# Layer 0 and both expert stages of a two-layer transformer: a 128 + 64 split of the up projection, a finer first stage and one-hot rows built on three engines

**Trace summary.** The page is one execution under the profiler, slowest core; times in us unless marked ns, Lnnn a source line. Parts: engine busy times, 40 slices in busy tenths (PEclk is TensorE's granted clock), DMA queues, the critical chain, the costliest instruction groups (busy, mean ns, idle before and its releaser), DMA issues.

```text
span 652.8 us, 11232 instructions
## 1 busy us (share of the span) xinstructions
PE 443.5 (68%) x3713; PEld 402.8 (62%) x3713; DVE 317.0 (49%) x1086; ACT 209.3 (32%) x481; POOL 205.3 (31%) x184
## 2 busy tenths in 40 slices
PE   5799142312541226999999943999998734989993
PEld 5655131211441225999999942999987633889993
DVE  1746899986758682222222216365543652222221
ACT  0036365554000002544544510333331001444541
POOL 0126433310100084455554322634411103333311
PEclk9989555555555555999999985979855655999997
DMA  8600000000110062888888423000000236699470
GB/s 276 170 0 1 0 2 1 1 2 1 60 52 1 15 145 62 201 207 222 217 224 204 98 35 101 2 1 3 2 1 1 84 73 178 166 285 271 118 216 18
DMA packets 37314, 60.63 MB, mean 93 GB/s; under 512 B 11598, under 2 KB 28350, under 8 KB 37022
## 3 DMA queue, kind: packets, MB, share of 16 engines
q1 hardware_dynamic: 30382, 49.86, 27.1%
q0 software_dynamic: 6896, 10.31, 7.8%
HBM read 51.30 MB, written 8.85 MB: 92 GB/s over the span
## 4 chain that ended last, share of the span: by engine, by line
PE 45%; DVE 25%; DMA 8%; SPq 7%; issue 7%; POOL 3%; ACT 3%; DVEq 0%; POOLq 0%; ACTq 0%
PE psum L665 13%; PE psum L676 7%; PE psum L724 4%; DMA B<-in_f_b 4%; PE psum L521 4%; DVE R L1251 2%; PE psum L599 2%; PE psum L478 2%; PE psum L493 2%; PE psum L774 2%; POOL R L423 2%; DMA R<-x_rows,gidx 1%; DMA pw<-in_a_pw 1%; DVE stats L1050 1%; PE psum L582 1%
## 5 line engine op out<-in xcount | busy, mean ns | idle before, releaser
L665 PE MATMUL psum<-XTG,W 96*128 96x128 f32 x1032 | 129.3, 284 | 3.8 <-DMA B<-in_f_b 3.7
L665 PEld LDWEIGHTS psum<-XTG,W 96*128 96x128 f32 x1032 | 124.7, 200 | 6.3 <-DMA B<-in_f_b 4.9
L902 ACT ACTIVATE R<-psum,B 128x128 f32<-128x128 f32 x258 | 75.9, 365 | 108.6 <-PE psum L665 108.6
L676 PE MATMUL psum<-W,R 128*128 128x192 f32 x516 | 90.8, 327 | 1.9 <-ACT R L902 1.8
L1391 DVE TENSOR_TENSOR OB<-psum,B 128x192 f32<-128x192 f32 x43 | 15.4, 358 | 157.6 <-PE psum L676 157.6
L676 PEld LDWEIGHTS psum<-W,R 128*128 128x128 f32 x516 | 83.0, 190 | 2.3 <-ACT R L902 1.9
L363 POOL TENSOR_TENSOR R<-R,hmask 96x888 bf16<-96x888 bf16 (+1 forms) x32 | 59.1, 1865 | 36.9 <-ACT R L921 25.1
L412 POOL DMA_INDIRECT y_rows<-OB,sidx x26 | 41.3, 1589 | 62.7 <-DVE OB L1393 62.3
L399 POOL DMA_INDIRECT R<-x_rows,gidx x43 | 42.2, 982 | 50.6 <-DVE sidx L1359 29.2
L902 ACT ACT_TABLE_LOAD x21 | 26.9, 1283 | 94.4 <-PEq L692 70.8
L521 PEld LDWEIGHTS psum<-R 96*111 96x111 f32 (+1 forms) x384 | 40.2, 190 | 1.7 <-issue 1.5
(11 more groups left out here) (223 smaller groups left out, 710.1 us busy)
## 6 DMA issues: line engine op xcount, KB each, us to landing
W<-in_f_w SPq DMA_DIRECT2D x58, 576.0 KB, 4.1
B<-in_f_b SPq DMA_DIRECT2D x28, 96.0 KB, 4.1
R<-in_patches SPq DMA_DIRECT2D x2, 1152.0 KB, 10.0
x_rows<-XN SPq DMA_DIRECT2D x2, 864.0 KB, 4.3
aw<-in_a_w SPq DMA_DIRECT2D x2, 432.0 KB, 9.9
y_rows<-zero SPq DMA_DIRECT2D x1, 864.0 KB, 7.7
y_rows<-H SPq DMA_DIRECT2D x1, 864.0 KB, 6.0
x_rows<-H SPq DMA_DIRECT2D x1, 864.0 KB, 6.1
```

The costliest lines, as they stand in the source:

```text
L665: last = pe.matmul(PS[:, 2 + 2 * j + f // 3, 128 * (f % 3):128 * (f % 3 + 1)], W1[j][:, k, 128 * f:128 * (f + 1)], XTG[j][:, k, :], start= ...
L676: last = pe.matmul(PS[:, 6 + j, 0:D], HT[j][:, f, :], W2[j][:, f, :], start=(f == 0), stop=(f == FT - 1))
L902: act.activation(HT[j][:, f, :], PS[:, 2 + 2 * j + f // 3, 128 * (f % 3):128 * (f % 3 + 1)], func, bias=B1[j][:, f:f + 1], scale=1.0).then ...
```

**Old kernel.**

| what | value |
|---|---|
| median of 3 runs | 649.78 us |
| profiled execution, its own time | 654.64 us |
| span of the profile | 652.8 us |
| TensorE, VectorE, ScalarE, GpSimd busy | 68%, 49%, 32%, 31% of the span |
| granted TensorE clock, 0 to 60 us (patches, first q, k, v) | 0.94 of full |
| granted clock, 60 to 86 / 86 to 190 / 190 to 262 us (attention 0, router 0) | 0.66 / 0.50 / 0.52 |
| granted clock, 280 to 420 us (most of expert stage 0) | 0.93 |
| granted clock, 560 to 652 us (expert stage 1) | 0.96 |
| 60 one-hot matrices of VectorE | 10.44 us from 231.25 |
| DMA in expert stage 1, three slices of 16.3 us | 285, 271, 118 GB/s |
| weight transfers of the expert stages | 58 of 576 KB, median 4.1 us from issue to landing |

**Task.**

```python
h = patches(x) @ W_proj.T + b_proj                   # 32 x 36 x 192
h = concatenate([cls_tok, h], axis=1)                # 32 x 37 x 192
h = h + attn0(layernorm(h))
h = h + ffn0(layernorm(h))
h = h + attn1(layernorm(h))
h = h + ffn1(layernorm(h))

def attn0(x):                                        # cut
    qkv = fake_quant(x @ fake_quant(qkv_w, s_w).T + qkv_b, s_a1)
    attn = fake_quant(q @ k.T * 16 ** -0.5, s_attn)
    e, total = int_softmax(attn, s_attn)
    p = 2.0 ** (-clip(log_round(round(total / e)), 0, 15))    # 0 where the rounded log is 16 or more
    return fake_quant(fake_quant(p @ v, s_a2) @ fake_quant(proj_w, s_p).T + proj_b, s_a3)

def ffn0(x):                                         # cut
    scores = softmax(x @ gate_weight.T).T            # 8 x 1184
    vals, idx = top_k(scores.reshape(-1), 2 * 1184)
    gate = zeros(8 * 1184).at[idx].add(vals).reshape(8, 1184)
    hid = gelu_tanh(einsum('sd,edh->esh', x, w1) + b1)
    return einsum('es,esd->sd', gate, einsum('esh,ehd->esd', hid, w2) + b2)

def ffn1(x):                                         # cut
    probs = softmax(x @ Ws + bs)
    out = (gelu(x @ W1[e] + b1[e]) @ W2[e] + b2[e])  # e = argmax(probs) of the token
    return out * max(probs)
```

**Patch.** The up weights lie in memory as a block of 128 channels x 768 columns, and beside it the other 64 channels with even blocks of 128 columns on partitions 0 to 63 and odd blocks on partitions 64 to 127. Six matmuls contract 128 channels, then six contract 64 channels, in turn on rows 0 to 63 and 64 to 127 of the array and into two banks. VectorE stages the last 64 channels twice, so that the transpose puts them on both halves. The gelus of a tile wait for the whole up projection, where they waited for each half of it. The diff also does the following. Image chunks of q, k, v become 4, 8, 8, 8, 4; the work on the first is moved ahead of the transposes of the others, and the last two patch tiles come after the first transposes. Constants are loaded from ScalarE's queue, and the weights of attention 0 no longer wait for all small loads. The one-hots are divided 50, 15 and 15 between VectorE, GpSimd and ScalarE (two operations each), and the latter two begin before the right-hand sides are built. The first six gathers wait for one index list less.

```diff
 TOPK = TOK * 2
 BC = 4
-IMG_CHUNKS = [(0, 12), (12, 12), (24, 8)]
+IMG_CHUNKS = [(0, 4), (4, 8), (12, 8), (20, 8), (28, 4)]
...
 NU = [NT * E, NT]
-POOL_U = 6
+def onehot_home(u):
+    n, e = divmod(u, E)
+    return "dve" if e < 5 else "pool" if e == 5 or (e == 6) == (n % 2 == 0) and e != 7 else "act"
+HOMES = [onehot_home(u) for u in range(NU[0])]
...
-        XS = [sb(f"XS{i}", [128, D]) for i in range(2)]
-        XTG = [sb(f"XTG{i}", [CK, 2, 128]) for i in range(2)]
+        XS = [sb(f"XS{i}", [128, 256]) for i in range(2)]
+        XTG = [sb(f"XTG{i}", [128, 2, 128]) for i in range(2)]
...
-        W1 = [sb(f"W1_{i}", [CK, 2, F]) for i in range(2)]
+        W1 = [sb(f"W1_{i}", [128, F + F // 2]) for i in range(2)]
...
-        NSMALL = 10
-        EMBED_LOADS = [(0, 1), (1, 3), (3, 6), (6, 9)]
+        NSMALL = 8
+        EMBED_LOADS = [(0, 1), (1, 2), (2, 4), (4, 6), (6, 9)]
...
-                    sp.dma_start(vrow["b_patch"][:], row(t["b_patch"])).then_inc(s["ld_bias"], 16)
-                    sp.wait_ge(s["mem_ready"], 1)
-                    sp.dma_start(H[0:B, NT - 1, :], t["cls"].partition_broadcast(B)).then_inc(s["ld_h"], 16)
-                    sp.dma_start(sc[:], row(t["scales"])).then_inc(s["ld_scale"], 16)
-                    for dst, src in ((ident[:], t["ident"]), (hmask[:], t["head_mask"]), (pmask[:], t["pair_mask"]), (imask[:], t["image_mask"]),
-                                     (causal[:], t["causal"]), (erank[:], row(t["expert_rank"]))):
-                        sp.dma_start(dst, src).then_inc(s["ld_const"], 16)
-            sp.dma_start(aw[0][:], t["a0_w"]).then_inc(s["ld_aw"], 16)
-            sp.dma_start(pw[0][:], t["a0_pw"]).then_inc(s["ld_aw"], 16)
-            small = [(vrow[k][:], row(t[k])) for k in ("a0_pb", "a1_pb")]
+                if k == 2:
+                    sp.dma_start(aw[0][:], t["a0_w"]).then_inc(s["ld_aw"], 16)
+                    sp.dma_start(pw[0][:], t["a0_pw"]).then_inc(s["ld_aw"], 16)
+            small = [(vrow["a1_pb"][:], row(t["a1_pb"]))]
             small += [(gate_w[0][:], t["f0_gw"]), (gate_w[1][:], t["f1_gw"]), (gate_b[:], row(t["f1_gb"])),
-                      (bqk[0][:], t["a0_bqkv"]), (bqk[1][:], t["a1_bqkv"]), (rel[:, 1:N], t["rel"]),
+                      (bqk[1][:], t["a1_bqkv"]), (rel[:, 1:N], t["rel"]),
                       (aw[1][:], t["a1_w"]), (pw[1][:], t["a1_pw"])]
             assert len(small) == NSMALL
             for dst, src in small:
...
             for c in range(NCH):
-                pool.wait_ge(l["k_ready"], 2 * (BC * c // 12) + 1)
+                pool.wait_ge(l["k_ready"], 3 * CHUNK_OF[c] + 1)
...
                 pool.wait_ge(a["rows_saved"], 96)
-                pool.wait_ge(a["idx_ready"], 3)
+                pool.wait_ge(a["idx_ready"], 2)
...
                 for i in range(ahead):
                     gather(i)
+                pool.wait_ge(a["idx_ready"], 3)
...
-            pool.wait_ge(L[0]["ah_ready"], 1)
+            pool.wait_ge(L[0]["lo_ready"], 1)
             for u in range(NU[0]):
-                if u % E >= POOL_U:
+                if HOMES[u] == "pool":
...
-            for k, (n0, n1) in enumerate(EMBED_LOADS):
-                pe.wait_ge(s[f"ld_patch{k}"], 16)
+            def embed(n0, n1):
                 for n in range(n0, n1):
-                    if n >= 8:
-                        pe.wait_ge(s["embed_acc"], n - 7)
+                    for k, (first, _) in enumerate(EMBED_LOADS):
+                        if n == first:
+                            pe.wait_ge(s[f"ld_patch{k}"], 16)
+                    if n == 7:
+                        pe.wait_ge(s["embed_acc"], 5)
                     for k in range(KP):
-                        last = pe.matmul(PS[:, n % 8, 0:D], patches[:, n, k, :], w_patch[:, k, :],
+                        last = pe.matmul(PS[:, EMBED_BANK[n], 0:D], patches[:, n, k, :], w_patch[:, k, :],
                                          start=(k == 0), stop=(k == KP - 1))
                     last.then_inc(s["embed_done"], 1)
...
-                    pe.wait_ge(s["embed_acc"], 8)
+                    pe.wait_ge(s["embed_acc"], 4)
+                if n == 0 and g == 1:
+                    pe.wait_ge(s["embed_acc"], 9)
                 if g == 2:
...
-                pe.wait_ge(LN[0]["evac_a"], 4 if g else 2)
-                pe.wait_ge(LN[0]["evac_d"], 4 if g else 2)
+                pe.wait_ge(LN[0]["evac_a"], EVACS[g])
+                pe.wait_ge(LN[0]["evac_d"], EVACS[g])
+                if g == 0:
+                    pe.wait_ge(s["embed_acc"], 7)
+                if g == 1:
+                    pe.wait_ge(LN[0]["evac_a"], 4)
+                    pe.wait_ge(LN[0]["evac_d"], 4)
                 for m in ms:
                     u = 6 * g + m
-                    if u >= 2:
+                    if u >= 2 and u not in (6, 7):
                         pe.wait_ge(l["qk_evac"], u - 1)
                     for k in range(2):
                         last = pe.matmul(PS[0:CK, QKV_BANKS[u > 5][u % 2], 0:nb * N], aw[0][:, k, CK * m:CK * (m + 1)],
...
+            pe.wait_ge(s["ld_patch"], 16)
+            embed(0, 7)
             transposes(0, 0)
-            transposes(0, 1)
+            embed(7, 9)
             l = L[0]
             pe.wait_ge(s["wq_ready"], 1)
             qkv(0)
-            transposes(0, 2)
             def scores(c, l, q, k, base):
                 pe.wait_ge(l["qbd_ready"], 2 * c + 2)
                 if c == 0:
                     pe.wait_ge(s["identb_ready"], 2)
                 if c == 0 and l is L[0]:
                     pe.wait_ge(l["qk_evac"], 6)
+                if c == 1 and l is L[0]:
+                    pe.wait_ge(LN[0]["evac_a"], 3)
+                    pe.wait_ge(LN[0]["evac_d"], 3)
                 if l is L[0]:
-                    pe.wait_ge(l["k_ready"], 2 * (BC * c // 12) + 2)
+                    pe.wait_ge(l["k_ready"], 3 * CHUNK_OF[c] + 2)
                 for i in range(ST):
                     b, g = (i // NG, i % NG) if l is L[0] else (i // (2 * NG) * 2 + i % 2, i % (2 * NG) // 2)
...
             QKB_K = QKB[:, 2:4, :]
-            qkv(1, range(3))
+            transposes(0, 1)
             scores(0, l, QBD0[0], QKB_K, 0)
-            qkv(1, range(3, 6))
+            transposes(0, 2)
+            qkv(1)
             scores(1, l, QBD0[1], QKB_K, 2)
+            qkv(2)
             pe.wait_ge(l["n_ready"], 1)
             scores(2, l, QBD0[0], QKB_K, 0)
-            qkv(2)
-            pe.wait_ge(l["k_ready"], 6)
+            qkv(3)
+            qkv(4)
+            pe.wait_ge(l["k_ready"], 15)
             for u in range(4):
                 if u >= 2:
                     pe.wait_ge(l["v_act"], u - 1)
...
-                        pe.wait_ge(l["ah_ready"], 1 + (u // E + 1) * POOL_U)
-                        pe.wait_ge(l["ah_pool"], (u // E + 1) * (E - POOL_U))
+                        pe.wait_ge(l["ah_ready"], 1 + HOMES[:u + E].count("dve"))
+                        pe.wait_ge(l["ah_pool"], HOMES[:u + E].count("pool"))
+                        pe.wait_ge(l["ah_act"], HOMES[:u + E].count("act"))
...
                     for m in range(2):
-                        last = pe.transpose(PS[0:CK, j, 128 * m:128 * (m + 1)], XS[j][:, CK * m:CK * (m + 1)], ident[:])
+                        last = pe.transpose(PS[:, j, 128 * m:128 * (m + 1)], XS[j][:, 128 * m:128 * (m + 1)], ident[:])
                     last.then_inc(l["tr_done"], 1)
                 def up(i, q, j):
                     pe.wait_ge(l["xt_ready"], i + 1)
                     pe.wait_ge(l[f"w1_in{j}"], 32 * q + 32)
                     for f in range(FT):
-                        for k in range(2):
-                            last = pe.matmul(PS[:, 2 + 2 * j + f // 3, 128 * (f % 3):128 * (f % 3 + 1)],
-                                             W1[j][:, k, 128 * f:128 * (f + 1)], XTG[j][:, k, :],
-                                             start=(k == 0), stop=(k == 1))
-                        if f % 3 == 2:
-                            last.then_inc(l["up_done"], 1)
+                        pe.matmul(PS[:, 2 + 2 * j + f % 2, 128 * (f // 2):128 * (f // 2 + 1)],
+                                  W1[j][:, 128 * f:128 * (f + 1)], XTG[j][:, 0, :], start=f < 2, stop=False,
+                                  skip_group_check=True)
+                    for f in range(FT):
+                        r = 64 * (f % 2)
+                        last = pe.matmul(PS[:, 2 + 2 * j + f % 2, 128 * (f // 2):128 * (f // 2 + 1)],
+                                         W1[j][r:r + 64, F + 128 * (f // 2):F + 128 * (f // 2 + 1)], XTG[j][r:r + 64, 1, :],
+                                         start=False, stop=f >= FT - 2, skip_group_check=True)
+                    last.then_inc(l["up_done"], 1)
                 def down(i, q, j):
                     pe.wait_ge(l["gelu_done"], 6 * i + 6)
...
-            evacuate(0, (0, 1))
```

(117 more changed lines are left out.)

**After the run.** New time over old: 1.0239, so slower.

| | before | after |
|---|---|---|
| median of 4 runs each | 650.37 us (646.59 to 652.07) | 663.68 us (660.96 to 669.97) |
| ratio of after to before, with its 95% interval | | 1.0239 (1.0185 to 1.0293) |
| profiled execution, its own time | 654.64 us | 669.97 us |
| span of the profile | 652.8 us | 668.2 us |

A forecast was written before the change was run, and what follows sets the result against it. TensorE was to pace the expert stages, VectorE attention 0, and one-hots the end of router 0's slot list. Savings of 10 (experts), 5 (router 0) and 8 (start) sum to 23 us from 649.8: 627 us, 8 in 10 between 613 and 639.

The forecast's parts named there:

- The lead of 13 us: Start: with q, k, v for 4 images first, scores come near 38 us, not 51.53; 8 us of the lead kept.
- VectorE's pace: Attention 0: from the first scores on, VectorE sets the speed, so the lead of 13 us mostly survives.
- the squeezed q, k, v: Attention 0: 28 images of q, k, v among the first chunks, 21 us of matmuls at full clock, twice that at 0.5.
- all 28 images at the half clock: Attention 0, part of the slower case of 658 us: 21 us more inside VectorE's first chunks; slower by over 1%: 0.03.
- Up projection, 0.5 us a tile on 20 tiles, 10 us: Expert stages: half-row records overlapping in pairs save 0.5 us a tile; 20 of 43 tiles earn it, 10 us.
- later gelus delay the refill: Expert stages: gelus start after the whole up projection, so a buffer is refilled later; not all 43 tiles earn the saving.
- 94 ns a record: Expert up projection: if weight loads hold the records back to this pace, 24 such would save 0.42 us a tile.
- Router 0, 5 us: Slot list and gathers of router 0: redivided one-hots give 4 us, earlier gathers 1 us.
- VectorE's 50: Router 0: VectorE's one-hots, 174 ns each, 8.7 us from 231.3, end last, at about 240.5 us.

**Why the prediction was wrong.**

The measured time is 663.7 us, 13.3 us above the kernel before (ratio 1.0239, 1.0185 to 1.0293); 627 us were forecast. The main cause is the start: the part of the diff ahead of router 0, put alone on the kernel before, took 665.7 us against 649.7 (ratio 1.0277), the whole loss. In the traces the rows behind attention 0 are ready 12.9 us later.

**The lead of 13 us that was to come from the start, of which 8 were kept: wrong in sign, and the step that failed.** The prediction said that q, k, v for only four images would let the first scores begin near 38 us in place of 51.5, and that attention 0, in chunks of four images, would then go on at VectorE's pace. Three things were off. (*Masks* are GpSimd's copies of a chunk's heads, which its scores need; *shares* are GpSimd's products of a chunk's exponentials and one over their sum; *differences* are VectorE's first operation on a chunk.)

- The scores began at 44.8 us. The constants had been issued from SyncE's queue ahead of most of the patches and were there at 8.6 us; from ScalarE's queue, beside all patches at once, the last of them landed at 22.2 us. The first layer norm waits for them. TensorE then stood 3.2 us, and the two late patch tiles took 7.2 us for 24 records, at a granted clock of 0.50 from 29.7 to 35 us, where before the change 96 took 15.9 us, 4.0 us for 24. With chunks of 12, 12 and 8 again but these loads and this order kept, everything in attention 0 came 6 us later than before.
- VectorE's pace is only reached once all q, k, v are made. Before, 24 of 32 images were through TensorE at 56.9 us, 3 us after the first differences; now 28 came behind the first scores. The masks of chunk 1 waited for casts that stood behind VectorE's work on chunk 0, and TensorE stood 5.4 us for these masks. In front of the later work of chunk 1 stood the casts of 20 images. At 80.8 us VectorE began seven casts, and they took 9.5 us, as a cast issued under one of GpSimd's masks took about as long as the mask (1.94 us beside 1.84 to 1.90 us). Those masks also stood ahead of the shares of chunk 1, ScalarE waited for the shares, and TensorE waited 8.2 us for ScalarE with q, k, v of the last four images still to do. With GpSimd's shares moved ahead of the masks and the masks behind the casts, 5.3 us came back in the trace, and the ratio of the start alone fell from 1.0277 to 1.0107.
- So chunk 0 was 6.6 us ahead of the kernel before, chunk 1 was 1.5 us ahead, chunk 2 was 4.5 us behind and chunk 3 12.9 us behind. From there each chunk takes 11.8 us in both kernels, and nothing is made up.

The prediction named the squeezed q, k, v as the way to end slower, with a chance of 3 in 100, but put it down to all 28 images at the half clock, 21 us more. The half clock had a share, and a smaller one. After the 5.4 us wait the granted clock was 0.50 until 66.5 us, and twenty q, k, v records took 7.88 us where the same number had taken 5.20 us: an estimate of 2.7 us, from these two rows. From 66.5 to 80 us it was 1.00, so the 9.5 us of casts from 80.8 us and TensorE's wait of 8.2 us beside them didn't come from slow q, k, v. For the greater part the engines' in-order queues waited for one another in a ring, and the clock was low behind such a wait.

On the held casts: the Trainium skill, "SBUF — State Buffer", under "Summary: rules for kernel authors", says that VectorE in its two-port mode, or with two SBUF inputs while GpSimd's operation reads SBUF, and GpSimd block one another fully, the second to issue waiting for the first. The trace agrees: a cast of 96x592 from int8 to bf16 takes 0.40 to 0.46 us alone and up to 1.95 us under a mask of 1.8 to 1.9 us.

**Up projection, 0.5 us a tile on 20 tiles, 10 us: the gain at the array is half as large, and it was spent.** With this part alone the kernel took 650.6 us against 649.7 (ratio 1.002, 0.9973 to 1.0067). The half-row records do overlap: 12 of them span 0.87 us where 12 full ones take 1.34. But 0.10 us goes at each change between full rows and half rows, and where nothing is waited for a tile goes from 4.85 to 4.57 us, 0.28 us less and not 0.5. In expert stage 0 from the tenth microsecond on, TensorE was busy 113.3 us where it had been busy 120.8 us, and idle 11.3 us where it had been idle 0.8 us. Two things delay the gelus: they wait for the whole up projection, and in every second tile a table load of 1.28 us came between that wait and the first gelu, as the compiler had hung the wait on the load. There the last gelu ends 3 us behind the up projection. In router 0 and expert stage 0 TensorE waited 7.8 us before down projections (1.9 us for the gelus in the whole kernel before) and 3.9 us for weights (0.6 us before). With the two waits in the other order, which puts the load under the up projection, the up projection alone took 639.2 us (ratio 0.9894, 0.9799 to 0.9989) against 650.6 us; the two expert stages show 5.9 us of it, and the rest lies where the kernels are the same. TensorE's idle time in the same stretch of stage 0 fell only from 9.0 to 7.1 us by it. That the single wait of the gelus makes the rest is argued from the waits; no kernel undid it alone. That later gelus delay the refill had been foreseen; the table load had not, though the page of before had 21 of them in the gelus' line at 1.28 us. The working of the 0.5 us also held a slip: only 12 records are half-row, so 94 ns a record would have saved 0.21 us and not 0.42; they measured 73 ns.

The Trainium skill, "ScalarE activation tables: per-element evaluation and per-set limits", under "What a function is on this engine", gives a switch of tables as 1283 ns; the rows of this case have the same 1283 ns.

**Router 0, 5 us: right in size.** The first gather was issued 5.0 us sooner (15.7 us and not 20.7), counted from the end of the slots' low parts. This is read from one profile each; no kernel had this part alone. Two details were off. GpSimd's first one-hot took 3.25 us beside VectorE's 2.32 us operation on 128x2080, against a median of 0.70 us, so its 15 took 12.65 us and GpSimd ended with VectorE (249.5 and 250.1 us) and not well before it. And by the prediction's own terms VectorE's 50 end at 240.0 us, not 240.5.

What isn't settled: how the 6 us of the loads divide between the late constants and the two patch tiles behind the transposes; how the gain of GpSimd's new order divides between its shares and its masks; and what the masks of chunk 1 cost, for which TensorE stood 5.4 us. No kernel undid one of these alone.

**What to carry to other kernels.**

Work that is brought forward in one engine's queue pays only if the work it displaces has a place that nobody is waiting behind: follow the first few rounds by engine, and ask for each in-order queue what now stands ahead of the piece that the pacing engine needs, up to the point where the steady state begins. Where two waits stand before the first function of a loop, look which of them the compiler gives to the table load. And look whether the engine that consumes a faster result, and the refill behind it, move with it: here the 0.28 us a tile at TensorE was worth nothing measurable (ratio 1.002) while the gelus came later.

**What the runs showed of the hardware.**

- Alternating half-row f32 matmuls of 64x128x128: 12 records in 0.87 us, 73 ns a record, against 112 ns for full rows; the change from full rows to half rows and back cost about 0.10 us each.
- VectorE's cast of 96x592 from int8 to bf16: 0.46 us alone, 1.94 us under GpSimd's 96x888 bf16 mask of 1.84 to 1.90 us. GpSimd's one-hot (128x128, bf16): 0.70 us in the median, 3.25 us beside VectorE's 2.32 us operation with two inputs.
- Small constants issued at 0.7 to 5.9 us beside 274 GB/s of patches landed up to 17 us after their issue; with most of the patches issued behind them they were there at 8.6 us.
- The same instructions of attention 1 took 105.4 to 111.9 us in seven profiles and 120.6 us in one, with the granted clock at 0.70 in place of 0.77.
- TensorE stood 5.4 us at the start of attention 0, and the granted clock was then 0.50 until 66.5 us: twenty q, k, v records of 96x296 took 7.88 us in place of 5.20 us.
